# Gated cross-attention and fp8 feed-forward on one core: a weighing, a bias addition and the tail's products change places

### What is the reference?

```python
x = x + tanh(g_xattn[0]) * xattn(layernorm(x), ctx, ctx, mask, Wq, bq, Wo, bo)
x = x + tanh(g_ffn[0]) * ffn(layernorm(x), kernel, input_scale, kernel_scale, bias)

def xattn(q, k, v, ...):                       # 16 heads of 16, one weight Wq for q, k and v
    scores = where(mask == 0, -1e9, qh @ kh.T / sqrt(16))
    return (softmax(scores) @ vh) @ Wo.T + bo
def ffn(x, ...):                               # fp8 products, bf16 result plus bias
    return bf16((fp8(x / s_in) @ fp8(kernel / s_k)) * (s_in * s_k)) + bias
```

### What was edited?

In each of the first six steps, the second weighing of values stands ahead of the third scores by query instead of behind them. POOL's addition of the output bias waits in these steps until VectorE has split the maxima. In the tail, VectorE's two outputs of batch 5 (`t = B - 3`) move: the first from behind `last_second_norm(0)` to a place ahead of the late residuals, the second from behind `last_second_norm(1)` to a place ahead of it. The products of zeros (`keep_clock`) take a bank and a count; the seven of the first step stay, and three stand anew behind each of the last two transposes of u.

```diff
@@ POOL, steps i
                 if i < B - 2:
+                    wait(pool, nm_ready, f + 1)
                     add_output_bias(i)
                     if has(r):
                         second_deviation(r, 0)
@@ DVE, tail
             add_bias(t, 0)
+            output(t, 0)
             late_residual(0, 0)
             late_norm_stats(0, 0)
...
             late_norm_stats(1, 1)
             last_second_norm(0)
-            output(t, 0)
             add_bias(t, 1)
+            output(t, 1)
             last_second_norm(1)
-            output(t, 1)
             late_add_bias(0, 0)
@@ PE
-            def keep_clock():
-                wait(pe, vblk_ready, 2)
-                for n in range(7):
-                    mm(rear_ps[:, :], warm[:, 0:P], warm[:], start=True, stop=True)
+            def keep_clock(bank, count):
+                for n in range(count):
+                    mm(bank, warm[:, 0:P], warm[:], start=True, stop=True)
@@ PE, steps i
                 scores_by_query(f, 1)
+                weigh_values(c, 1)
                 scores_by_query(f, 2)
-                weigh_values(c, 1)
                 scores_by_query(f, 3)
...
                 if i == 0:
-                    keep_clock()
+                    wait(pe, vblk_ready, 2)
+                    keep_clock(rear, 7)
                     negmax_transpose(f)
@@ PE, tail
             late_u_transpose(1, 0)
+            keep_clock(front, 3)
             late_ffn_project(1, 0)
             late_u_transpose(1, 1)
+            keep_clock(front, 3)
             late_ffn_project(1, 1)
```

### Where does the old version spend its time?

One profiled execution on the slowest core, in us unless ns is written; L12 is line 12 of the kernel. 1 busy time (PEld: TensorE's weight loads), 2 busy tenths in 40 slices (PEclk: granted clock), 3 DMA queues, 4 the chain that ended last, 5 costly groups with the idle time before them and its releaser, 6 DMA issues.

```text
span 176.6 us, 3657 instructions
## 1 busy us (share of the span) xinstructions
PE 157.7 (89%) x1173; PEld 88.8 (50%) x1174; DVE 139.9 (79%) x295; ACT 129.9 (74%) x225; POOL 99.3 (56%) x138
## 2 busy tenths in 40 slices
PE   7988799989988989999999999999999889999830
PEld 2535432554456435853585358535853545378510
DVE  2655987877999919996999699749968897458994
ACT  2049799695875699969996999699579937862770
POOL 1748085923685688458944895459356914254600
PEclk9999999999999999999999999999999999999995
DMA  5976990012501174116512661164117412600046
GB/s 156 274 210 202 382 312 20 4 25 45 172 17 36 36 149 95 33 43 175 185 33 44 156 209 33 36 153 152 33 38 168 138 37 59 203 15 0 0 144 216
DMA packets 23250, 19.59 MB, mean 111 GB/s; under 512 B 9792, under 2 KB 19520, under 8 KB 23232
## 3 DMA queue, kind: packets, MB, share of 16 engines
q1 hardware_dynamic: 23232, 19.37, 38.7%
HBM read 11.56 MB, written 4.42 MB: 91 GB/s over the span
## 4 chain that ended last, share of the span: by engine, by line
PE 52%; DVE 26%; issue 8%; ACT 8%; POOL 2%; DMA 2%; ACTq 0%; DVEq 0%; POOLq 0%
DVE negmax L859 9%; PE front_ps L1140 9%; PE score L1200 8%; ACT probs L581 5%; PE score L1198 4%; PE score L1169 3%; PE den_ps L1259 3%; PE pv_ps L1259 3%; DVE negmax_b L867 2%; DVE z_lo L876 2%; PE pv_ps L1218 2%; PE score L1175 2%; PE score L1203 2%; PE rear_ps L1283 2%; DVE x_all L961 2%
## 5 line engine op out<-in xcount | busy, mean ns | idle before, releaser
L859 DVE TENSOR_REDUCE negmax<-score 128x16 f32<-128x1024 f32 x32 | 37.7, 1219 | 13.3 <-PE score L1175 13.3
L581 ACT ACTIVATE probs<-score 128x1024 f32<-128x1024 f32 x32 | 30.9, 1017 | 5.0 <-PE score L1203 4.8
L442 POOL TENSOR_TENSOR att<-rden_wide,pv 128x512 f32<-128x512 f32 x14 | 17.6, 1279 | 6.6 <-DMA rden_wide<-rden_scratch 6.4
L452 POOL TENSOR_TENSOR x_all<-x_all,bo_tg 128x1024 f32<-128x1024 f32 x8 | 19.0, 2370 | 0.0
L1175 PE MATMUL score<-k_hi,q_hi 64*128 64x256 f32 x128 | 18.6, 370 | 0.0
L1200 PE MATMUL score<-qf,k_pairs 32*128 32x512 f32 x128 | 18.2, 640 | 0.0
L415 POOL TENSOR_SCALAR mbias<-mask_ti 128x512 bf16<-128x512 int32 x8 | 15.8, 1980 | 3.6 <-PE score L1203 3.2
L482 POOL TENSOR_SCALAR vare<-mv 128x2 f32<-128x2 f32 x12 | 2.8, 230 | 26.5 <-DVE mv L972 26.5
L1169 PE MATMUL score<-cb,mbias 64*128 64x512 bf16 x64 | 12.5, 384 | 3.6 <-DVE negmax L859 1.6
L1218 PE MATMUL pv_ps<-probs,v_ones 64*32 64x512 f32 x112 | 15.2, 600 | 0.5 <-ACT weighed L614 0.5
L1218 PE MATMUL den_ps<-probs,v_ones 64*32 64x512 f32 x112 | 15.2, 601 | 0.0
(11 more groups left out here) (186 smaller groups left out, 390.9 us busy)
## 6 DMA issues: line engine op xcount, KB each, us to landing
rden_wide<-rden_scratch SPq DMA_DIRECT2D x14, 256.0 KB
out_dram<-x_all SPq DMA_DIRECT2D x6, 512.0 KB, 3.5
mask_ti<-in_mask_t_dram SPq DMA_DIRECT2D x16, 128.0 KB, 3.7
x_all<-in_x_dram SPq DMA_DIRECT2D x1, 2048.0 KB, 12.3
pv<-weighed SPq DMA_DIRECT2D x56, 32.0 KB, 2.0
x_all<-in_x_dram SPq DMA_DIRECT2D x3, 512.0 KB, 7.9
out_dram<-x_all SPq DMA_DIRECT2D x4, 256.0 KB, 2.1
x_all<-in_x_dram SPq DMA_DIRECT2D x2, 256.0 KB, 2.8
```

The lines of the kernel that those rows point to most:

```text
L442: pool.tensor_tensor(att[:, m], rden_wide[:, m], pv[r % 2][:, m], ALU.mult).then_inc(att_ready, 1)
L452: pool.tensor_tensor(x_all[:, f], x_all[:, f], bo_tg[:].unsqueeze(1).broadcast_to((P, TILES, D)), ALU.add).then_inc(xres_ready, 1)
L581: nc.scalar.activation(probs[:, 2 * g:2 * g + 2], score[g % 2][:, :].rearrange("p (a s) -> p a s", a=2), ACT.Exp, scale=float(DK) ** -0.5) ...
L859: nc.vector.tensor_reduce(negmax[:, n], score[n % 2][:, :].rearrange("p (h j) -> p h j", h=H), AX_X, ALU.max, negate=True).then_inc(max_do ...
```

### How long did it take before?

| what | value |
|---|---|
| time, median of 3 (lowest to highest) | 178.95 us (178.54 to 179.13) |
| the profiled execution: its own time, its span | 178.55 us, 176.6 us |
| TensorE (PE) busy | 157.7 us, 89% |
| VectorE (DVE) busy | 139.9 us, 79% |
| ScalarE (ACT) busy | 129.9 us, 74% |
| GpSimd (POOL) busy | 99.3 us, 56% |
| chain that ended last: PE, DVE, issue, ACT, POOL | 52%, 26%, 8%, 8%, 2% |
| L452, POOL's addition of the output bias | 8 times, mean 2370 ns |
| L1169, first product of scores by query: PE idle before it | 3.6 us in all, 1.6 us of it ended by DVE's maxima (L859) |
| granted TensorE clock, 12 to 172 us | 1.00 |

### Faster or slower?

Run time stayed within half a per cent, up by 0.31%.

The kernel became slower: 179.38 us (median of 20 runs, 178.69 to 179.87) beside 178.81 us before (178.30 to 179.62), a ratio of 1.0031 with a 95% interval of 1.0017 to 1.0044. The profiled execution after has a span of 177.3 us. TensorE's mean granted clock was 0.999 in it and 0.990 before, so the clock does not explain the loss.

The account below looks back on a forecast made before the run. TensorE was taken as busy 89% of the span, with the chain changing hands within each step; 1.2 + 0.9 + 0.4 + 0.65 = 3.15 us off 178.95 us gave 175.8 us, range 174.2 to 178.0.

Parts of the forecast that it names:

- The weighing fills TensorE's wait for the first maximum: Early weighing on TensorE: fills some 0.25 us in each of six steps, 1.6 us in all; 0.4 us counted as gain.
- The third scores come later, but VectorE has another maximum to take first: Third scores behind the early weighing: their delay was taken to be covered by another maximum on VectorE; no loss counted.
- The cast falls to 0.30 us once POOL waits for the split: VectorE's cast of the maxima, freed from POOL's bias addition: 1.2 us gained in the step at 53 us, 0.9 us over the others.
- The bias addition takes about as long as what VectorE does between split and statistics: POOL's bias addition runs beside residual, reciprocal and statistics on VectorE, leaving POOL free when the deviation is due; no loss counted.
- The tail saves 0.65 us: Tail on VectorE: one output of 0.74 us moves into waits for TensorE of 0.64 and 0.34 us, saving 0.65 us.
- The products of zeros cost and bring nothing: Products of zeros on TensorE: they stand where it waits anyway, at a granted clock of 1.00; nothing counted.
- The strongest way to a slower kernel: Late bias addition holds exponentials some 0.4 us in five steps, later third scores hold maxima: about 180.3 us; slower given 0.08.

### Why was the prediction wrong?

The forecast was 175.8 us, 3.15 us faster; measured were 179.38 us, 0.3% slower. The main cause is the early weighing. It writes the PSUM banks that ScalarE is still copying from the weighing before, so TensorE waited 4.5 us for these copies instead of 0.5 us, and the third scores behind it, with the third row maximum that VectorE takes from them, came late. With the weighing put back alone the kernel took 176.34 us (ratio to before 0.9834); with the weighing left early but those copies made some 0.6 us sooner it took 176.55 us (0.9855), and TensorE's wait was 1.6 us.

- *The weighing fills TensorE's wait for the first maximum, worth 0.4 us.* This is the step that failed. The forecast priced the wait that the move removes (1.6 us in all, and it did go) and not the wait that the weighing itself has: its own code waits until the copies of the first weighing are done, and these come behind two exponentials and two copies of values on ScalarE. Its price, with the rest of the change in place, was 3.0 us by the two times (179.38 - 176.34), or 3.5 us by their ratios to the kernel before, timed beside each (1.0031 and 0.9834), instead of a gain. Without this term the forecast's sum would have been 176.2 us, near the 176.34 us measured with the weighing put back.
- *The third scores come later, but VectorE has another maximum to take first.* Wrong as well. The slack was used up: the third maximum began 3.75 us behind the first instead of 2.89 us in the step at 101 us, and VectorE stood idle for 0.78 us. Over five steps the third maxima came 3.60 us later than with the weighing put back, and the steps were 3.33 us longer.
- *The cast falls to 0.30 us once POOL waits for the split (the cast and the subtraction behind the maxima), worth 1.2 us in the step at 53 us and 0.9 us over the others.* Right in mechanism; all eight casts took 0.28 to 0.29 us. With the weighing as before, the late bias addition made 176.34 us of 178.18 us, 1.8 us. But the shares were off and made up for each other in part: beside the kernel before, that kernel's step at 53 us, where the cast had taken 2.24 us, is 1.51 us shorter (17.25 us instead of 18.76 us), and the four steps behind it only 0.47 us in all (70.18 us instead of 70.65 us).
- *The bias addition takes about as long as what VectorE does between split and statistics, so POOL is free again just when the deviation is due.* This was too tight. In the step at 108 us VectorE took 2.01 us from the split to the statistics, and POOL's addition 2.40 us: it ended at 111.18 us, the statistics at 110.71 us. The order split, bias addition, deviation, norm, exponentials became one chain, while before the deviation waited for the statistics alone. With the weighing put back the hold was there too, and these steps were still a little shorter than before. With the early weighing the delay of the third maxima came through to the exponentials nearly one for one; with the early weighing and the bias addition not made to wait, about half of it did. In that last kernel the split also came so late that in the four steps the cast took 0.28 to 0.29 us without any wait of POOL, so that the wait could save nothing there. Hence the two parts hurt each other: the late bias addition saves 1.1% without the early weighing and costs 0.5% with it.
- *The tail saves 0.65 us.* Nearly right. VectorE's last stretch, from the first residual of the last batch to its last output, took 10.95 us before and 10.42 us after, 0.53 us less. The two ends:

```profile
164.37 0.75 DVE L931 SCALAR_TENSOR_TENSOR x_all<-score,tgate,x_all 128x512 f32<-128x512 f32 x1 [0.34 <-PE score L1308]
...
168.45 0.42 DVE L912 TENSOR_TENSOR yb<-y,bias_b 128x512 bf16<-128x512 bf16 x1
168.91 0.75 DVE L918 SCALAR_TENSOR_TENSOR x_all<-yb,tgate,x_all 128x512 f32<-128x512 bf16 x1
...
174.04 0.75 DVE L962 SCALAR_TENSOR_TENSOR x_all<-last_yb,tgate,x_all 128x512 f32<-128x512 bf16 x1
```

  The missing 0.12 us lies at 168 us: the output now stands right behind the addition that it needs and begins 0.46 us behind its start, where a different operation used to follow 0.34 us behind.
- *The products of zeros cost and bring nothing.* No trace contradicts it, but it is not shown: they were not tried apart from the tail. The tail's outputs and these products, without the other two parts, took 178.18 us beside 179.21 us.
- *The strongest way to a slower kernel: the bias addition ends behind the statistics and the later third scores hold the maxima, 180.3 us.* Both did happen, but slower was given a chance of only 0.08, and the cause of the later scores, the copies, was not named.

### What carries over to other kernels?

When work is moved ahead into another wait, price the waits that it brings along as well as the one it fills: here a product moved ahead still needed its PSUM banks emptied, and the copies that emptied them stood in another engine's queue. Moving an operation behind the event that it used to obstruct puts it in series with that event, so a delay of the event, which cost about half of itself here before, now reaches what follows nearly in full. Two parts of a change can each look cheap and lose together; here only the runs of each part with and without the other showed it.

### What did the runs show of the hardware?

A cast or subtraction of the maxima on VectorE that comes behind the start of POOL's addition is not slowed in proportion; it is held until the addition ends. Before the change, POOL's addition ran from 52.84 to 55.24 us, and the cast begun at 53.14 us took 2.24 us, to 55.38 us, where it takes 0.28 to 0.29 us alone. Not every VectorE operation was held: the subtraction with one input in PSUM (L876), begun at 106.61 us within POOL's addition from 105.87 to 108.24 us, took its usual 0.68 us. With only the tail changed the cast began first and got through in 0.47 us, and it was the subtraction, 0.43 us elsewhere, that took 2.50 us:

```profile
53.41 0.47 DVE L867 CAST negmax_b<-negmax 128x256 bf16<-128x256 f32 x1
53.68 2.44 POOL L452 TENSOR_TENSOR x_all<-x_all,bo_tg 128x1024 f32<-128x1024 f32 x1
53.91 2.50 DVE L870 TENSOR_TENSOR negmax_b<-negmax,negmax_b 128x256 bf16<-128x256 f32 x1
```

The Trainium skill, page "SBUF — State Buffer", section "Who interferes with whom", says that a VectorE cast in a two-port mode contends with GpSimd, and so does a VectorE operation with two SBUF inputs beside a GpSimd operation that reads SBUF; whichever engine issues first holds the shared ports for the whole instruction, and the other is blocked. These rows agree: POOL's own 2.4 us hardly changed (2.35 to 2.44 us in these two traces), and the VectorE operation that came behind its start ended 0.14 and 0.29 us behind its end. No row shows which mode the cast ran in.
